# Other half's first tile earlier, zero fill in eight pieces, router sums later, history columns by block and group

## The diff under test

The other half's first tile (tile 9 of the norms) goes to buffer 0 as soon as tile 6 there is normalized, and its statistics and normalization stand right behind those of tile 8, no longer at steps 6 and 9 of the B/C stage; later tiles use the buffers the other way round. The zero fill of `scr_n0` (4 MB) is issued in eight pieces at steps 26, 42, ... 138. The first router sum goes from step 14 to step 1, the others from steps 43 + 20j to 47 + 20j. The history columns were 128 and the 3 taps for blocks 0 to 7 (columns 0 to 1152) and 32 for the others (96 to 1152); they are now set by block for blocks 0 to 7 and by group of eight after that: 1152, 1092, 1076, 1066, 1058, 1054, 1052 and 1048 columns, then 1040, 1038, 1036, 1036, and 1034 for blocks 40 to 63. The mask keeps `history(b)` tokens of a block's two heads.

```diff
+def history(b):
+    if b < 8:
+        return (125, 65, 49, 39, 31, 27, 25, 21)[b]
+    return (13, 11, 9, 9, 7, 7, 7)[b // 8 - 1]
...
-        NEAR = [(96, 352), (448, 352), (800, 352)]
...
+        def oth_tile(j):
+            return 0 if j == 0 else (j + 1) % 2
+        def first_column(b):
+            return 125 - history(b)
+        def columns(b):
+            c0 = first_column(b)
+            n = (W - c0 + 5) // 6 * 2
+            return [(c0, n), (c0 + n, n), (c0 + 2 * n, W - c0 - 2 * n)]
...
             # SyncE
+            sp.wait_ge(a_norm, 7)
+            sp.dma_start(out=xt[0][:, :], in_=x_oth[0:128, :]).then_inc(d_x[0], 16)
             sp.wait_ge(v_scan, 9)
...
-            sp.wait_ge(v_set, 4)
-            sp.dma_start(out=scr_n0.rearrange("n (j c) -> n j c", j=64),
-                         in_=zer[:, :].rearrange("n (o c) -> n o c", o=1).broadcast_to((128, 64, 128))
-                         ).then_inc(d_zero, 16)
             sp.wait_ge(a_conv, 2)
             sp.dma_start(out=scr_C[0], in_=hsT[1][:, 0:T]).then_inc(d_ct, 16)
             def other_load(j):
-                sp.wait_ge(a_norm, 7 if j == 0 else 8 + j)
-                if j == 1:
+                sp.wait_ge(a_norm, 10 if j < 3 else 8 + j)
+                if j == 2:
...
-                sp.dma_start(out=xt[j % 2][:, :], in_=x_oth[j * 128:(j + 1) * 128, :]).then_inc(d_x[j % 2], 16)
+                sp.dma_start(out=xt[oth_tile(j)][:, :], in_=x_oth[j * 128:(j + 1) * 128, :]
+                             ).then_inc(d_x[oth_tile(j)], 16)
...
-            other_load(0)
+            def zero_fill(i):
+                if i == 0:
+                    sp.wait_ge(v_set, 4)
+                sp.dma_start(out=scr_n0[:, i * 1024:(i + 1) * 1024].rearrange("n (j c) -> n j c", j=8),
+                             in_=zer[:, :].rearrange("n (o c) -> n o c", o=1).broadcast_to((128, 8, 128))
+                             ).then_inc(d_zero, 16)
             for step in range(BC_STEPS):
...
+                i, q = divmod(step - 26, 16)
+                if q == 0 and 0 <= i < 8:
+                    zero_fill(i)
...
             # TensorE
-                if step == 14:
+                if step == 1:
                     pe.wait_ge(a_norm, 10)
                     q_sum(0, 8, False)
...
-                j, q = divmod(step - 43, 20)
+                j, q = divmod(step - 47, 20)
                 if q == 0 and 0 <= j < 7:
                     pe.wait_ge(a_norm, 11 + j)
                     q_sum((1 + j) % 2, 9 + j, False)
...
-                cols = THIRDS if b < 8 else NEAR
+                cols = columns(b)          # TensorE and ScalarE
...
             # VectorE, behind the own tiles
             evict_tile(8)
+            stats(9, 0, xt[0], d_x[0], 64)
+            factors(9, 0)
...
-                if step == 6:
-                    other_stats(0)
...
-                    factors(9, 0)          # at step 9
...
-                    c0 = 0 if b < 8 else 96
+                    c0 = first_column(b)   # VectorE and ScalarE
...
             # ScalarE, behind the own tiles
             evict_tile(8)
-            for gi in range(5, 9):
+            root(9, 0)
+            first_take(5)
+            normalize(9, 0, xt[0])
+            for gi in range(6, 9):
                 first_take(gi)
...
-                if step == 6:
-                    root(9, 0)
-                if step == 9:
-                    normalize(9, 0, xt[0])
...
             # host
-            hm[:16, 3:] = 1.0
-            hm[16:, 99:] = 1.0
+            for i in range(64):
+                hm[2 * i:2 * i + 2, 128 - history(i):] = 1.0
```

More of the change, by code:

```diff
@@ L412, in _ @@
                 sp.wait_ge(d_gt[hf], 128)
-            sp.wait_ge(d_zero, 16)
+            sp.wait_ge(d_zero, 128)
             sp.wait_ge(d_el, 32)
@@ L1086, in other_stats @@
             def other_stats(j):
-                stats(9 + j, j % 2, xt[j % 2], d_x[j % 2], 48 + 16 * (j // 2 + 1))
+                count = 64 + 16 * ((j + 1) // 2) if oth_tile(j) == 0 else 48 + 16 * (j // 2)
+                stats(9 + j, j % 2, xt[oth_tile(j)], d_x[oth_tile(j)], count)
             for step in range(BC_STEPS):
@@ L1151, in _ @@
                 ve.wait_ge(d_gt[hf], 128)
-            ve.wait_ge(d_zero, 16)
+            ve.wait_ge(d_zero, 128)
             ve.wait_ge(v_win, 3)
@@ L1608, in _ @@
                 if q == 0 and 0 <= j < 7:
-                    normalize(10 + j, (j + 1) % 2, xt[(j + 1) % 2])
+                    normalize(10 + j, (j + 1) % 2, xt[oth_tile(j + 1)])
                 if step % 24 == 11:
@@ L1719, in _ @@
             for b in range(NB):
-                cols = THIRDS if b < 8 else NEAR
+                cols = columns(b)
                 gi = GM + 5 * b
```

## The computation

```python
xn = _layernorm(x)                                   # x: 4 x 2048 x 4096
proj = xn @ in_proj_w.T                              # gate 8192, hBC 10240, dt 128
hBC = silu(causal_conv4(hBC) + conv_b)               # hs 8192, B and C: 8 groups x 128
dt = softplus(dt + dt_bias); A = -exp(A_log)         # A_log = log(1..128): head h decays with h + 1
# per chunk of 128 tokens and head: Y_diag = (C B^T * L) X, states = (B * decay)^T X,
# the states are carried from chunk to chunk with exp(A_cs[-1]), Y_off = C prev_state * exp(A_cs)
y = Y_diag + Y_off + D * hs
s = (group_rms_norm(y * silu(gate)) * norm_weight) @ out_proj_w.T
routing = softmax(xn[:, 611:2047].mean(axis=1) @ router_W.T + router_b)    # over both halves
lora = einsum('bser,eor,be->bso', xn @ A, B, routing) * 2
out = x + s * silu(xn @ W.T + b + lora)
```

## Baseline

| | before |
|---|---|
| time, median of 3 runs | 3723.55 us (3721.76 to 3863.61) |
| the profiled execution | 3722.42 us, span of its slowest core 3720.8 us |
| spans of the 8 cores | 3701.2 to 3720.8 us |
| busy: PE, DVE, ACT | 3512.5 (94%), 2335.3 (63%), 1088.2 us (29%) |
| chain that ended last | PE 88%, DVE 4%, DMA 3%, ACT 2% |
| PE busy in 140 to 180 us, 180 to 200 us | 8.42 of 40, 5.17 of 20 us |
| PE busy in 500 to 2200 us | all of it, granted clock 1.00 |

### Its profile

The page is one execution under the profiler, slowest core; times in us unless marked ns, Lnnn a source line. Parts: engine busy times, 40 slices in busy tenths (PEclk is TensorE's granted clock), DMA queues, the critical chain, the costliest instruction groups (busy, mean ns, idle before and its releaser), DMA issues.

```text
span 3720.8 us, 59992 instructions; the slowest of 8 cores (3701.2 to 3720.8 us)
## 1 busy us (share of the span) xinstructions
PE 3512.5 (94%) x21610; PEld 1878.5 (50%) x21610; DVE 2335.3 (63%) x4217; ACT 1088.2 (29%) x1347; POOL 136.4 (4%) x260
## 2 busy tenths in 40 slices
PE   4589699999999999999999999999998999969999
PEld 4356455555555555555555555544443344424444
DVE  5245356677777777777777777774342666636665
ACT  4233233343434444434344343321211000000000
POOL 1000000000000000000000000000000000000000
PEclk8889899999999999999999999999999999989999
DMA  9645355566666666666566656656547799987886
GB/s 256 127 111 148 105 140 133 138 153 156 159 153 161 156 160 159 153 158 166 154 158 155 156 156 156 156 121 138 113 97 164 175 196 196 199 216 163 194 196 168
DMA packets 225167, 587.70 MB, mean 158 GB/s; under 512 B 23218, under 2 KB 115394, under 8 KB 183394
## 3 DMA queue, kind: packets, MB, share of 16 engines
q0 software_dynamic: 35440, 255.44, 37.0%
q1 hardware_dynamic: 163698, 303.15, 25.8%
q10 hardware_dynamic: 25728, 25.17, 2.2%
HBM read 751.96 MB, written 86.51 MB: 225 GB/s over the span
## 4 chain that ended last, share of the span: by engine, by line
PE 88%; DVE 4%; DMA 3%; ACT 2%; issue 1%; ACTq 1%; SPq 1%; another core or an unknown queue 0%; DVEq 0%
PE bank L592 53%; PE bank L960 28%; PE bank L884 2%; PE bank L807 1%; DMA xn<-scr_q 1%; ACT xh L1533 1%; DVE bst L994 1%; DMA xt<-x_win 1%; DVE cacc L1031 1%; ACTq L1775 1%; PE bank L778 1%; PE bank L812 1%; PE bank L790 1%; SPq L365 1%; DVE xn L1399 0%
## 5 line engine op out<-in xcount | busy, mean ns | idle before, releaser
L592 PE MATMUL bank<-xn,wr 128*128 128x352 bf16 (+2 forms) x11936 | 2164.9, 339 | 58.6 <-ACT hbc L1546 48.1
L592 PEld LDWEIGHTS bank<-xn,wr 128*128 128x128 bf16 x11936 | 1148.5, 98 | 937.0 <-issue 80.5
L1031 DVE SCALAR_TENSOR_TENSOR cacc<-hbc,convw_sb,cacc 128x1056 f32<-128x1056 f32 (+2 forms) x240 | 320.4, 1335 | 26.4 <-DVE cacc L1028 0.9
L960 PE MATMUL bank<-xn,wr 128*128 128x512 bf16 x1440 | 324.0, 384 | 10.1 <-DVE xn L1399 10.1
L1793 ACT ACTIVATE c<-bank 128x512 f32<-128x512 f32 x135 | 80.5, 597 | 847.4 <-PE bank L960 821.8
L960 PE MATMUL bank<-x,wr 128*128 128x512 bf16 x1440 | 320.6, 379 | 0.0
L960 PE MATMUL bank<-xn,s 128*128 128x512 bf16 x1440 | 318.2, 379 | 0.0
L1294 DVE SCALAR_TENSOR_TENSOR stt<-stt,eal,bank 128x64 f32<-128x64 f32 x896 | 212.0, 277 | 47.8 <-DVE stt L1294 0.5
L1488 DVE TENSOR_TENSOR cu<-c,bank 128x512 f32<-128x512 f32 x45 | 30.9, 687 | 328.1 <-PE bank L960 328.1
L960 PEld LDWEIGHTS bank<-xn,wr 128*128 128x128 bf16 x1440 | 141.7, 99 | 185.2 <-issue 19.0
L960 PEld LDWEIGHTS bank<-x,wr 128*128 128x128 bf16 x1440 | 140.7, 98 | 170.1
(11 more groups left out here) (143 smaller groups left out, 2862.9 us busy)
## 6 DMA issues: line engine op xcount, KB each, us to landing
wr<-w_in_s POOLq DMA_DIRECT2D x145, 1024.0 KB, 10.2
lbc<-scr_acs SPq DMA_DIRECT2D x64, 1024.0 KB, 8.6
wr<-w_out_s POOLq DMA_DIRECT2D x64, 1024.0 KB, 14.3
wr<-w_ffn_s POOLq DMA_DIRECT2D x32, 1024.0 KB, 10.7
xt<-x_win SPq DMA_DIRECT2D x9, 2048.0 KB, 18.0
xt<-x_oth SPq DMA_DIRECT2D x8, 2048.0 KB, 11.4
gcb<-scr_G SPq DMA_DIRECT2D x64, 256.0 KB, 3.1
gcb<-scr_C SPq DMA_DIRECT2D x64, 256.0 KB, 4.0
```

Of the source, the lines that this page charges most:

```text
L592: mm = pe.matmul(pb[:, 0:n], wr[i % 4][:, k * 128:(k + 1) * 128], xn[:, k * W + c0:k * W + c0 + n], start=(k == 0), stop=(k == 31 and extr ...
L960: mm = pe.matmul(pb[:, :], weights[m][:, k, :], operand[m][:, k, :], start=(k == 0 and not added), stop=(k == 15), skip_group_check=True)
L1031: ve.scalar_tensor_tensor(cacc[:, 0:n], src[:, sh + k:sh + k + n], w[:, k:k + 1], cacc[:, 0:n], ALU.mult, ALU.add).then_inc(v_tap, 1)
```

## Forecast, written ahead of the run

TensorE was taken to bound the kernel where the change acts, by idle time in the B/C stage and gapless matmuls in the blocks. 36.7 + 4 + 22.8 - 2 - 1 = 60.5 us saved gave 3663 us, between 3645 and 3685.

## Timing with the edit

New time over old: 0.983, so faster.

The changed kernel takes 3659.3 us (median of 4 executions) against 3723.9 us before (median of 4): 64.6 us less, a ratio of 0.983 (95% interval 0.981 to 0.984). The profiled execution took 3657.1 us, its span is 3655.5 us on core 4, and the cores span 3642.4 to 3655.5 us. In some executions the cores of one die or both run some per cent longer at a lower clock; each of the two medians above holds one such execution (without it they are 3657.8 us, from 3657.1 to 3660.8, and 3723.6 us, from 3721.8 to 3724.2), and apart from these two medians such executions are left out.

What follows compares the result with a forecast made beforehand.

Steps and rivals of the forecast that it cites:

- the whole wait: B/C stage, ahead of step 12: TensorE's wait for ScalarE's eviction of group 10 should go entirely, 36.7 us saved.
- The early work: Before the B/C stage: the other half's first tile is loaded, measured and normalized under the last own products; no cost entered.
- The columns: Blocks 1 to 63: 1,738 history columns dropped, times 32 matmuls each, at 0.411 ns a column, 22.8 us saved.
- The clock: B/C stage, matmuls soon after the long wait: they run slowly and should recover, 4 us saved.
- The router sums: B/C stage: moving them only moves TensorE's wait to a product; each sum costs some 0.4 us, 2 us lost.
- The pieces: Zero fill in the B/C stage: eight pieces of 4.2 us each fit in the DMA queues' free time, perhaps 1 us lost.
- The slower ending: B/C stage: each piece delays transfers by 4.2 us and the clock falls; some 74 us cost, 3737 us; chance of slower 0.03.

## Looking back

### Why the prediction was right, and which terms were not

The prediction was 3663 us, between 3645 and 3685, with 0.85 on "within 2%"; measured were 3659.3 us, 1.7% less than before. It forecast 60.5 us and 64.6 came. That the total is so close is partly luck. The prediction had 37.7 us for the B/C stage and 22.8 us for the blocks, and 42.2 and 23.3 us came; 1.4 us more ahead of the B/C stage and 4.1 us more behind the blocks, which it did not have, took some back (medians of the cores). The median core's span fell by 57.5 us, the slowest one's by 65.3 us.

**The main cause.** Two thirds of the gain (42.2 of 65.5 us in the two stages that gained) come from the B/C stage, the 168 steps of products between the own tiles and the 64 blocks, and most of that from one wait of TensorE, 36.7 us long, ahead of the stage's step 12. ScalarE executes in order, and the root for the other half's first tile stood ahead of an eviction that TensorE needed. The root waited for the tile's statistics, these for its load, and the load stood in SyncE's queue behind a 4 MB zero fill. Before the change (timelines of SyncE, VectorE and ScalarE):

```profile
152.65 0.61 SPq L361 DMA_DIRECT2D scr_n<-zer  x1
...
176.34 0.39 SPq L374 DMA_DIRECT2D xt<-x_oth  x1
...
187.26 4.84 DVE L994 BATCH_NORM_STATS2 bst<-xt 128x6 f32<-128x512 f32 x8 [34.52 <-DMA xt<-x_oth]
...
192.72 1.28 ACT L1523 ACT_TABLE_LOAD   x1 [42.54 <-DVE mv L999]
194.02 0.29 ACT L1523 ACTIVATE sd<-mv,beps 128x1 f32<-128x1 f32 x1
194.22 0.47 ACT L1546 ACTIVATE hbc<-bank 128x384 f32<-128x384 f32 x1
```

The last row is the eviction; TensorE's products follow at 194.83 us. The prediction read this chain from the trace and took the whole wait off: it is gone, and the B/C stage went from 350.6 to 308.4 us (median of the cores). The parts were taken apart on the chip. With the tile early and the router sums late, but the fill in one transfer at its old place, the stage takes 315.2 us, so these two are worth some 35 us. With the fill in pieces but the tile in its old place, it takes 329.0 us: the wait only halves, to 18.4 us on the profiled core (11.9 to 19.5 us over the eight), since the load and the statistics then stand bare. With the tile early and the fill in pieces but the sums as before, it takes 310.1 us. The two overlap: the early tile removes all of the wait, the pieces half of it or more, and on top of the early tile the pieces bring 6.8 us, by the stores and tile loads that no longer stand behind the fill. The Trainium skill, in "DMA: Bandwidth & Descriptors", section "Queues, rings and completion order", has each DMA engine consume descriptors in ring order. The trace agrees as far as it goes: the fill landed 27.5 us after its issue, and the tile, issued 23.7 us after the fill, landed behind it, 34.4 us after that issue. Most of the tile's delay came earlier, while the store behind the fill took 22.90 us to issue.

**The early work is free.** The prediction took nothing for the statistics and normalization behind the own tiles. ScalarE's 3.80 us lie between two evictions and the one behind them still waits 0.72 us for TensorE, so the early work costs nothing there. The own tiles took 1.4 us longer in the median, and 1.8 to 2.9 us longer in the other kernels here whether they had the early tile or not.

**The columns.** Forecast: 1,738 columns times 32 matmuls at 0.411 ns, 22.8 us, all on the path. The blocks went from 2008.3 to 1985.0 us, 23.3 us; with the columns alone 22.5 us. The slope comes out at 23.3 us / 55,616 = 0.419 ns a column. The Trainium skill, in "TensorE: Matmul & The Clock Gate", section "Back-to-back issue gap", gives N / 2.4 + 2.5 ns for an isolated warm matmul of N columns, 0.417 ns a column. The trace agrees with this slope, and not with the 131 ns that the section has for a matmul of 512 columns in a sustained stream: here 512 columns took 223.8 ns. Why the forecast held: in the blocks TensorE had no idle time ahead of any product, and the 352 columns of a matmul take 158.1 ns, more than the 98 ns (mean) of the weight load that runs beside it.

**The clock.** The prediction had 4 us for matmuls that run slowly behind the long wait. The B/C stage fell by 42.2 us, its idle time by 36.4 us: 35.6 us from step 8 on (75.7 to 40.1) and 0.8 us ahead of it (a wait of 1.41 us became 0.61 us). So 5.8 us came from matmuls that run faster. Of TensorE's busy time (medians of the cores), 3.6 us went ahead of step 20, where the long wait had stood (57.5 to 53.9 us), and 1.6 us behind it (205.9 to 204.3 us). With the sums early the first part is 3.6 us in one kernel and 1.4 us in another, and the second is not there. So the 4 us were about right for the wait, at the high end, and the rest came with the late sums. The granted clock of the slowest core over that stage rose from 0.87 to 0.93. Behind the long wait it was 0.76 (195 to 215 us); now it is 0.87 from 151 to 171 us and 0.97 from 171 to 210 us. Before the slow part the engine had stood still for 37 us, with a granted clock of 0.53, near the lower of its two levels (1.2 and 2.4 GHz).

**The router sums, wrong in sign.** The prediction said that moving them changes which instruction waits and not how long, and would cost 2 us. The waits did as it said: 30.6 us of small ones before, 31.7 after, and 1.1 us less idle time from step 8 on (0.3 us less over the whole stage) when only the sums are put back. But with the sums put back the stage took 312.1 us and not 308.4, and with the tile early and the fill in pieces but the sums as before it took 310.1 us: moving the sums saved 1.7 to 3.7 us of this stage. The step that failed counted idle time alone and left out the clock behind a wait that ends in a sum. Behind step 20 TensorE was busy for 206.2 and 206.5 us with the sums early, for 204.3 and 204.2 us with the sums late, some 2 us less, in two profiles each. A stretch of 72 matmuls there took 11.8 to 11.9 us instead of 10.2 on 23 of 40 cores with the sums early and on none of 16 with the sums late. The other 2.2 us of the 3.7 stood ahead of step 20 in one of the two kernels with early sums only; their cause stays open. Why the sum's place has this effect on the clock is not shown either.

**The pieces.** Forecast 1 us lost in the DMA queues. With the tile early, the fill in pieces and the sums early, the idle time from step 8 is 38.9 to 39.0 us, 37.2 to 37.3 us without the 1.7 us ahead of the transposes of the decay table (`dec`). Before, it was 37.0 us in the median core once the long wait and the 2.5 to 3.9 us ahead of the same transposes are taken off. So the pieces cost some 0.3 us. (The prediction took 33.7 / 8 = 4.2 us for a piece. The 33.7 us are the blocked issue and the tile's own landing; the fill itself landed in 27.5 us, 3.4 us for an eighth of it.)

**The rest gives some back.** Behind the blocks the median rose from 1245.9 to 1250.0 us. It lies anywhere from 1241 to 1257 us over the cores of all these kernels, with the old columns and the new, and rises with how long TensorE waits there, for operands loaded back from memory above all: 39.3 us for these on core 0 of the changed kernel (1243.4 us in all), 47.8 us on its core 4 (1253.2 us). What sorts the cores was not tried, and whether the change shifted them is not shown.

**The slower ending.** The prediction's rival had each of the eight pieces hold the transfers behind it by 4.2 us and drop the clock at each. The small waits of the stage grew by 1.1 us in all (30.6 to 31.7), and that came with the late sums, so nothing of it happened.

### What to carry to other kernels

Where one engine waits long, follow the wait through the program order of every engine on the way: here the product waited for an eviction, the eviction stood behind a root whose tile only the router needed, at the end of the stage, and the root behind a fill that shared a queue. Moving the work that was not yet needed to a place where its engines had time took the whole wait; making the transfer ahead of it small took about half. Take columns off at the slope between two widths in rows without idle time, and expect all of it. When work is moved into or out of a wait, look at the clock behind the wait too, not only at the idle time.

### What the runs showed of the hardware

- A 4 MB fill of 512-byte pieces from one small tile took 27.5 us to land, about 152 GB/s, and held up the next DMA instruction of the same queue for 22.9 us (20.8 to 23.6 us over the eight cores; 21.4 us in another run). Eight fills of 512 KB each were issued in 0.4 to 2.0 us.
- The same instructions with the same waits ran 1.3 to 1.7 us longer on some cores than on others in a stretch of 16 or 10 us, granted clock 0.85 against 0.92 in the first. The first stood behind a 5.6 us wait and the second behind one of 1.3 us, and both waits ended in 32 one-column matmuls. In the second of these stretches 23 of 40 cores did so, in five kernels with these matmuls right behind the wait, and none of 16 in the two kernels with them four steps later.
